# Order of waits, and zero products for TensorE, in a kernel with a dynamic-programming table and a serial walk

### What does this kernel compute?

```python
def _dtw_cost(D):                      # R[i,j] = D[i,j] + min(R[i-1,j], R[i,j-1], R[i-1,j-1])
    ...
    _, rows = lax.scan(row_step, row0, D[1:])
...
def step(carry, _):                    # walk back from the end, always to the cheapest neighbour
    i, j, done = carry
    cd = jnp.where((i > 0) & (j > 0), R[jnp.maximum(i - 1, 0), jnp.maximum(j - 1, 0)], BIG)
    cu = jnp.where(i > 0, R[jnp.maximum(i - 1, 0), j], BIG)
    cl = jnp.where(j > 0, R[i, jnp.maximum(j - 1, 0)], BIG)
    choice = jnp.argmin(jnp.stack([cd, cu, cl]))
...
expanded = jnp.zeros((T_large, d), dtype=small.dtype).at[j_idx].add(contrib)
...
x = x + _L1_xattn_ref(ctx_1024, _layernorm(x, axis=-1))
x = x + _L1_ffn_ref(_layernorm(x, axis=-1), ...)
```

### What was edited?

Fourteen pairs of waits are written in the other order, so that in each the wait that was second, or last, is now first. One product of zeros with 512 columns is put behind TensorE's work of each table step from step 10 on (64 output rows, on the upper 64 partitions of the bank that the step's edge used), and one (128 output rows, bank 4) behind each product of the walk.

```diff
             def wave(k):
 
+                if k:
+                    dve.wait_ge(sum_ok, k)
                 if k >= NM:
                     dve.wait_ge(up_ok, (k - NM) // 2 + 1)
                 if k < FED:
...
                 if k >= 2:
                     dve.wait_ge(edge_ok, k - 1)
-                if k:
-                    dve.wait_ge(sum_ok, k)
                 V.tensor_tensor(MT[0:LN, k % NM, 1:SP], WT[0:LN, k, 1:SP], WT[0:LN, k, 0:CB], ALU.min).then_inc(m1_ok, 1)
...
+            def keep(bank):
+
+                mm(PS[HP:P, bank, 0:512], idle[:, 0:HP], idle[:, :], skip_group_check=True)
+
             for k in range(EARLY, NK):
                 edges(k)
...
                 if k in WAYS:
                     ways_T(WAYS[k])
+                if k >= FED - 4:
+                    keep(EB[k % 2])
...
                 pe.wait_ge(hit_ok, n + 1)
                 mm(PS[:, 5, i:i + 1], blk1[:, :], hs[:, n % 2:n % 2 + 1]).then_inc(b_ps, 1)
+                stir(4, 1)
...
             def hidden(h):
...
+                dve.wait_ge(silu_ok, 2 * h + 1)
                 dve.wait_ge(u_ps, 2 * h + 1)
-                dve.wait_ge(silu_ok, 2 * h + 1)
...
             def residual(h):
+                dve.wait_ge(wo_ps, (h + 1) * half)
                 dve.wait_ge(bo_add, h + 1)
-                dve.wait_ge(wo_ps, (h + 1) * half)
```

More of the change, by code:

```diff
@@ L618, in gate @@
                 nc.scalar.activation(HS[:, 0:2, c], PS[:, b[0], :].rearrange("p (c t) -> p c t", c=2), ACT.Silu, scale=DQ).then_inc(silu_ok, 1)
+                act.wait_ge(u_ps, 2 * h + 2)
                 act.wait_ge(g_ps, 2 * h + 2)
-                act.wait_ge(u_ps, 2 * h + 2)
                 nc.scalar.activation(HS[:, 2, c], PS[:, b[2], 0:HC], ACT.Silu, scale=DQ).then_inc(silu_ok, 1)
@@ L639, in _ @@
                     nc.scalar.activation(warm[:, 0:1], warm[:, 1:2], ACT.Sqrt)
+                act.wait_ge(d_ps, h + 1)
                 act.wait_ge(aa_ok, 1)
-                act.wait_ge(d_ps, h + 1)
                 nc.scalar.activation(DPS[:, c], PS[:, DB[h], 0:HC], ACT.Relu, bias=aa[:, :]).then_inc(d_pos, 1)
@@ L760, in values @@
                 c0, c1 = n * CB_V, min((n + 1) * CB_V, NC)
+                dve.wait_ge(v_ps, n + 1)
                 dve.wait_ge(c_heads, 2)
-                dve.wait_ge(v_ps, n + 1)
                 V.tensor_tensor(VX[:, c0:c1, :, 0:HD], PS[:, (6, 4, 6)[n], 0:(c1 - c0) * D].rearrange("p (c h d) -> p c h d", h=NH, d=HD),
@@ L795, in _ @@
             remainders(0)
+            dve.wait_ge(k3_ps, 1)
             dve.wait_ge(c_heads, 1)
-            dve.wait_ge(k3_ps, 1)
             dve.wait_ge(kb_ok, 1)
@@ L833, in ffn_rows @@
             def ffn_rows(h):
+                dve.wait_ge(pow_ok, h + 1)
                 dve.wait_ge(x1_ok, h + 1)
-                dve.wait_ge(pow_ok, h + 1)
                 for t in range(h * half, (h + 1) * half):
@@ L847, in hidden @@
                 b = FB[h]
+                dve.wait_ge(silu_ok, 2 * h + 1)
                 dve.wait_ge(u_ps, 2 * h + 1)
-                dve.wait_ge(silu_ok, 2 * h + 1)
                 V.scalar_tensor_tensor(HT[:, 0:2, c], PS[:, b[1], :].rearrange("p (c t) -> p c t", c=2), DQ, HS[:, 0:2, c],
                                        ALU.mult, ALU.mult).then_inc(h_ok, 1)
+                dve.wait_ge(silu_ok, 2 * h + 2)
                 dve.wait_ge(u_ps, 2 * h + 2)
-                dve.wait_ge(silu_ok, 2 * h + 2)
                 V.scalar_tensor_tensor(HT[:, 2, c], PS[:, b[2], HC:2 * HC], DQ, HS[:, 2, c], ALU.mult, ALU.mult).then_inc(h_ok, 1)
@@ L863, in cost_rows @@
             def cost_rows(h):
+                dve.wait_ge(pow2_ok, h + 1)
                 dve.wait_ge(x2_ok, h + 1)
-                dve.wait_ge(pow2_ok, h + 1)
                 for t in range(h * half, (h + 1) * half):
@@ L989, in _ @@
             stats(mixed, 3, 0, QO, x3_ok)
+            dve.wait_ge(pow3_ok, 1)
             dve.wait_ge(x3_ok, 1)
-            dve.wait_ge(pow3_ok, 1)
             for t in range(QO):
@@ L1457, in _ @@
             codes(last)
+            pe.wait_ge(ci_ok, 1)
             pe.wait_ge(c_walk, 1)
-            pe.wait_ge(ci_ok, 1)
             mm(PS[:, 5, RF:RF + 1], sgn[:, :], cif[:, :]).then_inc(came_ps, 1)
@@ L1477, in _ @@
                        skip_group_check=True)
+            pe.wait_ge(pm_ok, 1)
             pe.wait_ge(ld_rows, 32)
-            pe.wait_ge(pm_ok, 1)
             for q in range(QO):
@@ L1490, in _ @@
             stir(2, 1)
+            pe.wait_ge(oxT_sb, 1)
             pe.wait_ge(ld_w2, 16)
-            pe.wait_ge(oxT_sb, 1)
             for q in range(QO):
@@ L1498, in first @@
             def first(e):
+                if e > 1:
+                    pe.wait_ge(ac_ok, e - 1)
                 if e < LOW_POOL:
@@ L1502, in first @@
                     pe.wait_ge(w_lo2, e - LOW_POOL + 1)
-                if e > 1:
-                    pe.wait_ge(ac_ok, e - 1)
                 for j, done in ((0, eg_ps), (1, eu_ps)):
```

### What does the profiler show before the change?

The page is one execution under the profiler, slowest core; times in us unless marked ns, Lnnn a source line. Parts: engine busy times, 40 slices in busy tenths (PEclk is TensorE's granted clock), DMA queues, the critical chain, the costliest instruction groups (busy, mean ns, idle before and its releaser), DMA issues.

```text
span 156.4 us, 2907 instructions; the slowest of 8 cores (155.4 to 156.4 us)
## 1 busy us (share of the span) xinstructions
PE 123.5 (79%) x1013; PEld 101.5 (65%) x1013; DVE 99.5 (64%) x371; ACT 60.2 (38%) x142; POOL 38.7 (25%) x110
## 2 busy tenths in 40 slices
PE   6979999999866869988887999933333377999992
PEld 1649988999654548955665789712112172889992
DVE  1784796753576965778888888654444444895653
ACT  3244356546463716366456654541000001413120
POOL 6865968894546340000000000000000001000000
PEclk9999999999999999996555555555555559999999
DMA  4499820000000001100000000000000000000001
GB/s 104 84 301 310 290 94 6 0 0 4 0 0 0 2 0 45 41 5 2 0 0 4 0 0 4 2 0 0 0 0 0 0 0 0 6 0 0 4 0 34
DMA packets 2328, 5.25 MB, mean 34 GB/s; under 512 B 978, under 2 KB 1696, under 8 KB 2058
## 3 DMA queue, kind: packets, MB, share of 16 engines
q1 hardware_dynamic: 2168, 4.81, 10.5%
q10 hardware_dynamic: 146, 0.25, 0.9%
HBM read 4.72 MB, written 0.35 MB: 32 GB/s over the span
## 4 chain that ended last, share of the span: by engine, by line
issue 49%; PE 36%; DVE 10%; POOL 2%; ACT 1%; POOLq 1%; DVEq 0%; ACTq 0%
PE PS L1065 31%; PE PS L1102 2%; DVE bst L707 1%; PE PS L1174 1%; POOL rstd L480 1%; DVE X L829 1%; POOL PICK L499 1%; ACT XNT L511 1%; DVE mv L710 1%; PE PS L1140 1%; DVE X L860 1%; POOLq L128 0%; DVE XTL L843 0%; DVE PT L717 0%; DVE HT L1002 0%
## 5 line engine op out<-in xcount | busy, mean ns | idle before, releaser
L480 POOL TENSOR_TENSOR rstd<-std,less_half 128x2 f32<-128x2 f32 x5 | 3.5, 704 | 82.0 <-DVE std L713 82.0
L1065 PEld LDWEIGHTS PS<-WT,EDGE 128*64 128x64 f32 x102 | 14.5, 188 | 9.9 <-DVE WT L943 9.4
L1065 PE MATMUL PS<-WT,EDGE 128*64 128x1 f32 x102 | 16.6, 232 | 4.1 <-DVE WT L943 3.2
L1065 PE MATMUL PS<-WT,ZW 128*64 128x128 f32 (+1 forms) x108 | 19.6, 396 | 0.0
L1065 PE MATMUL PS<-hs,blk 128*128 128x1 f16 x39 | 7.3, 187 | 14.2 <-DVE hit L961 14.2
L961 DVE SCALAR_TENSOR_TENSOR hit<-JH,PS,FT 128x16 f32<-128x16 f32 x39 | 9.3, 240 | 11.9 <-PE PS L1065 10.8
L941 DVE TENSOR_TENSOR MT<-WT 16x64 f32<-16x64 f32 x53 | 11.1, 209 | 7.8 <-PE PS L1065 3.0
L1065 PEld LDWEIGHTS PS<-hs,blk 128*128 128x128 f16 x39 | 4.1, 105 | 17.4 <-DVE hit L961 17.4
L943 DVE TENSOR_TENSOR_SCAN WT<-MT,PS,PT 16x65 f32<-16x65 f32 x39 | 13.5, 346 | 1.5 <-DVE MT L941 0.2
L1065 PE MATMUL PS<-idle 128*128 128x512 bf16 (+2 forms) x39 | 12.6, 404 | 1.5 <-POOL idle L356 1.5
L511 ACT ACTIVATE WT<-WT 16x128 f32<-16x128 f32 (+1 forms) x27 | 8.3, 307 | 9.5 <-DVE WT L943 9.0
(11 more groups left out here) (265 smaller groups left out, 320.5 us busy)
## 6 DMA issues: line engine op xcount, KB each, us to landing
MW<-in_moe_dram SPq DMA_DIRECT2D x1, 2048.0 KB, 12.1
MW<-in_moe_dram SPq DMA_DIRECT2D x1, 1028.0 KB, 14.4
wi<-in_ffn_dram SPq DMA_DIRECT2D x1, 576.0 KB, 5.7
AR<-in_rest_dram SPq DMA_DIRECT2D x1, 258.0 KB, 3.3
X<-in_x_dram SPq DMA_DIRECT2D x2, 128.0 KB, 3.3
AF<-in_first_dram ACTq DMA_DIRECT2D x1, 243.5 KB, 4.2
cost_rows<-PT SPq DMA_DIRECT2D x2, 64.0 KB
out_dram<-XO SPq DMA_DIRECT2D x1, 128.0 KB, 1.9
```

The lines of the kernel that those rows point to most:

```text
L480: G.tensor_tensor(rstd[:, n, t0:t1], std[:, n, t0:t1], less_half[:, 0:t1 - t0], ALU.pow).then_inc(done, 1)
L1065: return nc.tensor.matmul(o, l, r, start=start, stop=stop, **kw)
```

### What were the times without the change?

| what | value |
|---|---|
| time, median of 3 (lowest to highest) | 158.1 us (158.05 to 158.11) |
| profiled execution: its time, span of the slowest core shown | 158.08 us, 156.4 us |
| mean granted clock of the eight cores | 0.80 to 0.84 |
| busy: PE, DVE, ACT, POOL | 123.5, 99.5, 60.2, 38.7 us |
| table's first minimum, last scan | 56.99 us, 98.99 us |
| first product of the walk | 105.05 us |
| granted clock 66 to 72, 72 to 129, from 132 us | 0.97, 0.50, 1.00 |
| PE busy 126 to 129 us | 2.89 of 3.00 us |
| shortest product of zeros with 512 columns | 220 ns |

### What was predicted before the run?

Two chains were taken to bind: VectorE's alternating minimum and scan in the table, VectorE and TensorE alternating in the walk. Sum: 158.1 - 3.2 - 2.7 + 0.5 - 0.8 - 0.3 = 151.6 us, range 148.5 to 155.8.

### Did it help?

Change in run time: -2.7%.

The kernel takes 153.91 us (median of 4, 153.57 to 154.18) where the kernel before took 158.11 us (158.05 to 158.13): ratio 0.9734, 95% interval 0.9714 to 0.9754, 4.2 us less. The profiled execution took 153.57 us, the fastest of the four, its slowest core's span 151.9 us, against 158.08 and 156.4 us.

The account below looks back on a forecast made before the run.

Parts of the forecast that it names:

- Waits in the table: Table steps: blocking wait written first starts its engine 0.09 us sooner in about 36 of 53 steps, 3.2 us less.
- Clock in the table: Table: one zero product per step should keep TensorE busy enough to hold the clock, filler fitting a 0.64 us step.
- Clock in the walk: Walk: at full clock, load and product of one column lose about 0.07 us, 39 times, 2.7 us less.
- Dip ahead of the walk: Sparse 5 us before the walk: the clock may dip there and cost 0.5 us in the walk.
- Picking behind the walk: Packed products behind the walk (126 to 129 us), at half clock before, give 0.8 us.
- Other waits: Reordered waits other than those of the table steps: 0.3 us less.
- The feared end: Table and walk: clock falls despite fillers, TensorE bounds the table, walk's step grows 0.1 us: about 165 us; slower 0.15.

### Why the prediction came out as it did

The kernel went from 158.11 to 153.91 us; 151.6 us were forecast, in a range of 148.5 to 155.8. The main cause of the gain is the order of the waits before the minimum of each table step: with the wait for the scan's sum, the one that blocks, written first and nothing else changed, the kernel took 155.88 us, 2.1 us less of the 4.2; with all fifteen exchanges and no zeros it took 155.47 us, 2.5 us less. The zeros without the exchanges give 0.9 us (157.13 us). The remaining 0.8 us comes only from both together.

- **Waits in the table: right.** The forecast took 0.09 us off each of some 36 steps of 0.73 us, 3.2 us in all, from the gap of 0.13 us behind a scan against 0.03 us behind a single wait. In 33 steps the gap went to 0.03 or 0.04 us, a step of 0.73 us became one of 0.63, and the table lost 3.14 us; four early steps wait 0.06 to 0.13 us longer, for TensorE. The number of waits is unchanged, so what cost time is waits written ahead of the one that blocks. The Trainium skill (Perfetto Trace Analysis, "Identifying Dependency Chains") says that an instruction waiting on several engines may have EventSemaphore instructions inserted ahead of it with the further conditions. If the wait written first is the one that the instruction itself keeps, the measured gaps fit this, but no run here shows which instruction held which wait.
- **Clock in the table: it was kept, and was needed, in a way that the sum did not spell out.** Zeros without the new order leave the table at 41.96 us against 42.00: at a step of 0.73 us TensorE keeps up at half clock. The new order without zeros leaves it at 39.72 us, since at a step of 0.63 us TensorE at half clock (busy 5.95 of 6 us) makes VectorE wait up to 0.33 us. With both it is 38.86 us: 0.86 us that neither part has alone.
- **Clock in the walk: the step that failed.** The forecast gave the weight load and the product of one column 0.07 us less at full clock, a size for which it named no row, 39 times, 2.7 us. The product went from 0.19 to 0.18 us (187 to 177 ns on average), the load stayed at about 0.10, the step went from 0.53 to 0.52 us and the walk lost 0.31 us. Twice the clock hardly shortens a product with one column. The Trainium skill (TensorE: Matmul & The Clock Gate, "Single matmul latency") gives a single bf16 product a fixed part of about 183 ns at half and 166 ns at full clock. The trace's 187 and 177 ns, for an fp16 product, are near these, with a difference of 10 ns in place of 17.
- **Dip ahead of the walk: it came, and was free.** 0.5 us were set aside for a dip in the 5 us between table and walk. The clock fell to 0.50 around 102 us, but even then the zeros fit between two steps of the walk: 0.53 us a step, as before.
- **Stretch between table and walk: its gain was left out of the sum.** It took 4.66 us in place of 5.76, and 4.72 with the zeros alone, with the waits in their old order: TensorE's codes and sums, which it issues there one after another, run at full clock for most of it.
- **Picking behind the walk: right.** 0.8 us were forecast, 0.82 came (3.91 to 3.09 us); without the walk's zeros it takes 3.85 us.
- **Experts: a loss left out.** On the slowest core they took 20.48 in place of 19.71 us, on three others 20.32 to 20.48, and on the remaining four 19.62 to 19.64. The clock, in the kernel before at full from 130 us on, fell on the slowest core to 0.51 in 130 to 132 us, behind a stretch (126 to 128 us) with TensorE busy 0.91 of 2 us. Why it fell on just four cores stays open: in that stretch one core with TensorE busy 1.04 of 2 us kept the clock, and one with 1.26 us lost it. In the kernel before, the picking's packed products (PE busy 2.89 of 3 us in 126 to 129 us) and seven zero products stood ahead, and the clock rose behind them, at about 129.5 us. With eleven products of zeros in place of seven ahead of the last norm the experts kept the full clock on all cores, and the kernel took 153.0 us. Filling the thinly used stretch kept the clock, so that stretch, and not the long use at full clock ahead of it, is what cost it. Without the walk's zeros the experts are at full clock as well, the walk and the picking give up 0.31 + 0.76 us for the experts' 0.86, and the kernel takes 153.48 us: so the walk's zeros bring nothing measurable.
- **Other waits: right by the runs without zeros.** 0.3 us were forecast; the fourteen other exchanges brought 0.4 us (155.88 to 155.47 us). In the changed kernel's own profile they do not show as a sum: the table began 0.15 us later on its slowest core, and the last norm and the router took 0.07 us less.

The feared end, the clock falling in the table under the zeros and 165 us, did not come: the granted clock is 1.00 in the table from 66 to 96 us.

So 6.5 us less were forecast and 4.2 came. Two errors, of 2.4 us in the walk and 0.8 us in the experts, made the forecast too low; the forgotten 1.1 us behind the table and the dip's 0.5 us that was not paid made half of that good. That leaves 4.9 us. Of the other 0.7 us, 0.4 is the small terms of the slowest core, above all the other waits whose gain does not show there, and 0.3 is the distance of the median from the profiled execution. That the forecast missed by only 2.3 us is in part owed to errors that ran against each other; the walk's and the experts' alone would have put it 3.2 us off.

### What carries over to other kernels?

Where an instruction has several waits in a loop that binds, look at the gap between the releaser's end and the start: 0.13 us where a single wait shows 0.03 is worth reordering so that the wait that ends last is written first; here that was worth 2.1 us over 53 steps. Shortening a step on one engine can make the next engine the bound at its present clock, so test the two parts of a change apart and together. Zeros that kept TensorE's clock paid where many products follow one another (1.1 us behind the table, 0.8 us in the picking, which four of eight cores lost again in the experts), not where one narrow product is waited for (0.01 us a step); and after adding them, look for the stage into which the next dip of the clock has moved.

### What did the runs show of the hardware that was not expected?

- On VectorE the delay from the blocking wait's release to the start depends on its place among the waits: 0.03 to 0.04 us first, 0.09 to 0.10 second, 0.13 third or fourth.
- A product of a 128 x 128 fp16 matrix with one column takes 0.19 us at half and 0.18 us at full clock, its weight load 0.10 us at both.
- A product of zeros with 512 columns directly behind it does not delay the next step of a 0.53 us chain even at half clock.
- With zeros added the clock still dips, on cores one by one and in different stages: in the changed kernel at the experts' start on four of eight cores; with the zeros and the waits in their old order in the picking on one core, and on six others the experts took 20.33 to 20.48 us in place of 19.7, and on the one of these looked at the clock was 0.53 where they begin.
- The output's transfer took 1.8 to 1.9 us from issue to landing on 60 of the 64 cores of the eight profiled executions, and 2.4 to 2.9 us on four, two of them in the changed kernel's. Why is not shown; a slowest core with such a transfer adds up to 1 us to the time that has nothing to do with the waits.
